# Work moved between VectorE, GpSimd, ScalarE and TensorE in the attention stage of a four-stage transformer kernel

**Profile.** How to read it: one execution, slowest core, us unless ns; L and a number is a source line. 1 busy time by engine, 2 the same in 40 slices (tenths; PEclk the granted TensorE clock), 3 DMA queues, 4 the chain that set the end, 5 groups by cost and what they waited for, 6 DMA issues and landing times. The chain is left out here.

```text
span 1419.4 us, 21388 instructions
## 1 busy us (share of the span) xinstructions
PE 1070.4 (75%) x7246; PEld 567.3 (40%) x7247; DVE 892.3 (63%) x1596; ACT 602.9 (42%) x988; POOL 540.5 (38%) x356
## 2 busy tenths in 40 slices
PE   4730698888667778798889888889735999999930
PEld 2410344333224444454444444443312565555610
DVE  3897799999569997998867884445301222222225
ACT  1664366666346655665545544321101332323310
POOL 1101112223124555456434644525664224066335
PEclk8875899999857779799999999999967999999975
DMA  8220320101199210000000000013354544477438
GB/s 306 112 86 33 135 100 36 54 36 54 32 300 391 83 20 1 31 12 9 16 16 1 1 16 16 1 60 122 134 193 144 182 152 147 162 255 239 143 107 270
DMA packets 87429, 149.24 MB, mean 105 GB/s; under 512 B 23232, under 2 KB 41408, under 8 KB 86464
## 3 DMA queue, kind: packets, MB, share of 16 engines
q1 hardware_dynamic: 68896, 108.34, 22.2%
q10 hardware_dynamic: 13344, 23.21, 5.1%
q0 software_dynamic: 5120, 16.78, 3.6%
HBM read 92.46 MB, written 55.85 MB: 104 GB/s over the span
## 5 line engine op out<-in xcount | busy, mean ns | idle before, releaser
L1193 POOL TENSOR_TENSOR routed_place<-routed_place 128x1024 bf16<-128x1024 f32 (+1 forms) x128 | 192.7, 1526 | 207.3 <-PE mid_psO L954 168.7
L1465 DVE TENSOR_REDUCE mid_mx<-mid_psM 128x1 f32<-128x512 f32 x256 | 167.2, 683 | 55.1 <-PE mid_psM L929 53.4
L1308 ACT ACTIVATE routed_place<-mid_psS 128x512 f32<-128x512 f32 x256 | 149.5, 600 | 91.1 <-PE mid_psS L938 89.3
L1723 POOL TENSOR_TENSOR routed_place<-routed_place 128x3840 bf16<-128x3840 f32 x16 | 105.4, 6584 | 166.0 <-DMA routed_place<-in_w2T 166.0
L929 PE MATMUL mid_psM<-mid_KT,routed_place 96*128 96x512 bf16 x256 | 113.8, 447 | 26.5 <-DVE mid_mx L1465 25.7
L547 PE MATMUL ffn_psG<-first_wgv,ffn_hqT 128*128 128x512 bf16 x512 | 120.2, 386 | 15.2 <-DVE ffn_u L715 13.7
L1016 PE MATMUL mid_psW<-routed_place 128*128 128x512 bf16 (+1 forms) x432 | 102.2, 388 | 9.5 <-DVE mid_sg L1535 9.2
L1936 DVE TENSOR_TENSOR moe_hT<-moe_psH,moe_hT 128x256 bf16<-128x256 f32 x40 | 17.0, 425 | 145.8 <-ACT moe_hT L1891 145.8
L938 PE MATMUL mid_psS<-routed_place,mid_KT 98*128 98x512 bf16 x256 | 107.4, 423 | 0.0
L1834 PE MATMUL moe_psY<-routed_place,moe_hT 128*128 x360 | 88.5, 390 | 6.5 <-issue 3.7
L1478 DVE TENSOR_TENSOR routed_place<-routed_place 128x640 bf16<-128x640 f32 x64 | 86.0, 1346 | 5.0 <-ACT routed_place L1308 3.9
(11 more groups left out here) (236 smaller groups left out, 2154.7 us busy)
## 6 DMA issues: line engine op xcount, KB each, us to landing
tokens_sorted<-mid_hT SPq DMA_DIRECT2D x12, 1024.0 KB, 14.0
routed_place<-in_w1T SPq DMA_DIRECT2D x16, 704.0 KB, 4.9
routed_place<-in_w3T SPq DMA_DIRECT2D x16, 704.0 KB, 6.9
moe_xin<-tokens_sorted ACTq DMA_DIRECT2D x40, 256.0 KB, 2.7
experts_out<-moe_y ACTq DMA_DIRECT2D x40, 256.0 KB, 3.6
first_raw<-in_w_gvT SPq DMA_DIRECT2D x4, 2048.0 KB, 14.6
experts_out<-mid_hT SPq DMA_DIRECT2D x8, 1024.0 KB, 13.1
routed_place<-in_w2T SPq DMA_DIRECT2D x16, 512.0 KB, 8.1
```

The lines of the kernel that those rows point to most:

```text
L1193: pool.tensor_tensor(E_lo[n % 2][:, c0:c1], E[n % 3][:, c0:c1], E_hi[n % 3][:, c0:c1], ALU.subtract).then_inc(s_elp, 1)
L1308: act.activation(E[n % 3][:, j * CH:(j + 1) * CH], psS[q % 3][:], ACT.Exp, scale=HEAD_SCALE).then_inc(s_e, 1)
L1465: dve.tensor_reduce(mx[:, h, i:i + 1], psM[n % 2][:], AX.X, ALU.max, negate=True).then_inc(s_mx, 1)
L1723: pool.tensor_tensor(r.wlo[:, slot, 0:main], r.w[:, slot, 0:main], r.whi[:, slot, 0:main], ALU.subtract).then_inc(r.s_lo, 1)
```

**Starting point.**

- time, median of 3: 1421.47 us (1414.54 to 1426.44)
- the profiled execution: 1421.17 us, span 1419.4 us
- PE / DVE / ACT / POOL busy: 1070.4 / 892.3 / 602.9 / 540.5 us
- the middle stage's heads: about 423 to 868 us of the span
- its tail, to the last residual: about 868 to 1072 us
- DVE row maxima, L1465: 256 of 683 ns
- DVE low exponentials, L1478: 64 of 1346 ns
- DVE normalising, L1487 and L1488 (470 to 870 us): 385 and 475 ns a head
- POOL gate product L1202, low half of it L1207 (470 to 870 us): 1272 and 1197 ns
- POOL low halves of expert weights, L1723: 16 of 6584 ns

**Reference program.**

```python
x = x + tanh(g_xattn[0]) * L0_xattn(layernorm(x), ctx, ...)
x = x + tanh(g_ffn[0])   * L0_ffn(layernorm(x), ...)          # quantised, 2048 hidden
x = x + tanh(g_xattn[1]) * L1_xattn(layernorm(x), ctx, ctx, Wc, bc)
x = x + tanh(g_ffn[1])   * L1_ffn(layernorm(x), gate_w, w1, w2, w3, sw1, sw2, sw3)

# L1_xattn: 16 heads of 32, keys and values in 4 groups of 4 heads, S = 512
scores = einsum('bghsd,bgtd->bghst', qh, kh) / sqrt(32)
out = einsum('bghst,bgtd->bghsd', softmax(scores), vh)
return out @ Wc.T + bc

# L1_ffn: top 2 of 16 experts (352 wide) for each token, and one shared SwiGLU (704 wide)
h = silu(t @ sw1.T) * (t @ sw3.T);  z = h @ sw2.T
```

**Change tried.** In the middle stage:

- GpSimd does the low half of the exponentials in three pieces (batch 0, VectorE keeps 640 columns) or four pieces of 512 (later batches, VectorE none); their buffers are three in place of two. GpSimd also does the low half of q, the two halves of the negated maxima, and normalises the heads' outputs; VectorE keeps the reciprocal.
- ScalarE normalises q (four activations a group).
- The gate product of the shared expert is made by VectorE from PSUM (the copy by ScalarE and the product on GpSimd are gone); in the tail, VectorE also does the last batch's low halves, and the low halves of the first two experts' weights.
- The bias of the projection is added by one matmul with 2 rows instead of an addition on GpSimd.
- Units are given to other slots: in batches 1, 2, 3 of the loop there were 4, 12 and 12 units, now 6, 7 and 11; the tail had 8 + 12 units, now 12 + 12. Two of the down products of the last batch but one move behind the ranks.
- A fourth PSUM bank serves the end of the tail; the routed stage's first two token loads are issued at its end.
- In the stage before, GpSimd's split of a weight piece waits for VectorE's product of that step.

```diff
-    POOL_END = 11 * CH // 4
+    FIRST_LO = (0, CH, 2 * CH, 11 * CH // 4)
+    LATER_LO = (0, CH, 2 * CH, 3 * CH, 4 * CH)
...
+        SHARED_AT = {1: {10: (0, 0), 11: (0, 1), 12: (0, 2), 13: (0, 3), 14: (0, 4), 15: (0, 5)},
+                     2: {0: (0, 6), 5: (0, 7), 6: (0, 8), 7: (0, 9), 8: (0, 10), 9: (0, 11), 11: (0, 12), 12: (0, 13),
+                         13: (0, 14), 14: (0, 15), 15: (1, 0)},
+                     3: {0: (1, 1, 2), 5: (1, 3, 4), 6: (1, 5, 6), 7: (1, 7, 8), 8: (1, 9), 9: (1, 10), 10: (1, 11),
+                         12: (1, 12), 13: (1, 13), 14: (1, 14), 15: (1, 15)}}
...
@@ TensorE: projection @@
+                nc.tensor.matmul(bank[:], k.onesb[0:2, :], bcr[:], start=True, stop=False)
...
@@ TensorE: a slot @@
-                for j in range(TB):
+                for j in range(2):
                     if ahead:
                         scores(n + 2, j)
                     if peak:
                         maximum(G + AHEAD, h, j)
...
+                for w in work[0:1]:
+                    wide(*w, psW)
+                if ahead:
+                    scores(n + 2, 2)
+                if peak:
+                    maximum(G + AHEAD, h, 2)
+                values(n, 0)
+                values(n, 1)
...
+                if ahead:
+                    scores(n + 2, 3)
+                if peak:
+                    maximum(G + AHEAD, h, 3)
+                values(n, 2)
+                values(n, 3)
...
@@ TensorE: the end of the tail @@
-            down(last - 1, 2, psS[0])
-            down(last - 1, 3, psS[1])
             pe.wait_ge(s_mx, TB * NH)
             pe.wait_ge(s_both, 1)
             nc.tensor.matmul(psR, k.below[:], both, start=True, stop=True)
             nc.tensor.matmul(psC, k.onesb[:], both, start=True, stop=True).then_inc(s_rank, 1)
+            down(last - 1, 2, psS[1])
+            down(last - 1, 3, psS[2])
             for u in range(UPS):
-                unit(last, u, (psW, psS[0], psS[1])[u % 3])
+                unit(last, u, (psW, psS[0], psS[1], psS[2])[u % 4])
...
@@ GpSimd @@
+                if n >= 3:
+                    pool.wait_ge(s_pv, n - 2)
+                ends = FIRST_LO if n < HEADS else LATER_LO
+                for j, (c0, c1) in enumerate(zip(ends, ends[1:])):
+                    pool.wait_ge(s_e, TB * n + 1 + j)
+                    pool.tensor_tensor(E_lo[n % 3][:, c0:c1], E[n % 3][:, c0:c1], E_hi[n % 3][:, c0:c1], ALU.subtract).then_inc(s_elp, 1)
...
+            def normalise(n):
...
+                pool.tensor_tensor(sm[:], raw[:, n % 4, :, 0:HD], raw[:, n % 4, :, HD + 2:VW], ALU.add).then_inc(s_add, 1)
...
+                pool.tensor_tensor(att[:, :, h * HD:(h + 1) * HD], sm[:], rs[:, n % 4, :].unsqueeze(2).broadcast_to((P, TB, HD)),
+                                   ALU.mult).then_inc(s_att, 1)
...
-            def hidden(b, m):
...
-                pool.tensor_tensor(h32[0:width, :], sg[0:width, :], bv[0:width, :], ALU.mult).then_inc(s_h, 1)
...
@@ GpSimd: a slot @@
+                if settled(b, s) is not None:
+                    hidden_lo(settled(b, s), len(SC) - 1)
+                for done in finished(n):
+                    normalise(done)
...
+                lows_of(wides(b, s))
+                if h == 1 and G + 3 < NG:
+                    split_q(G + 3)
+                if 1 <= n and n + 1 < NH:
+                    lower_exps(n + 1)
+                if h == HPG - 1 and G + AHEAD < NG:
+                    negative_maxima(G + AHEAD)
...
@@ GpSimd: the scatter @@
-                if t in (4, 8, 12):
-                    hidden(last, t // 4 + 2)
-                    hidden_lo(last, t // 4 + 2)
...
@@ ScalarE @@
+                    act.activation(qn[:, i, :], k.X[:, t, P * g:P * (g + 1)], ACT.Identity, scale=rstd[:, t:t + 1],
+                                   bias=mrstd[:, t:t + 1]).then_inc(s_qn, 1)
...
-                    act.activation(bv[0:width, :], bank[0:width, :], ACT.Copy, scale=0.5).then_inc(s_wa, 1)
...
@@ VectorE @@
+                    dve.scalar_tensor_tensor(h32[0:width, :], bank[0:width, :], 0.5, sg[0:width, :], ALU.mult, ALU.mult).then_inc(s_wd, 1)
...
@@ the stage before, GpSimd @@
                 pool.wait_ge(s_hi, i + 1)
+                pool.wait_ge(s_u, 4 * (i + FIRST + 1))
```

More of the change, by code:

```diff
@@ L868, in attend_and_share, with settled, lows @@
         u_at, w_at, w_read = {}, {}, {}
-        def wides(b, s):
[L872 to L880, removed]
+        SHARED_AT = {1: {10: (0, 0), 11: (0, 1), 12: (0, 2), 13: (0, 3), 14: (0, 4), 15: (0, 5)},
[4 rows of a table added]
+        def wides(b, s):
+            work = [("project", b - 1, s - 1)] if b and 1 <= s < 5 else []
+            m, *units = SHARED_AT.get(b, {}).get(s, (0,))
+            return work + [("unit", m, u) for u in units]
+        def settled(b, s):
+            return {(2, 10): 0, (3, 11): 1}.get((b, s))
+        def lows(n):
+            return 3 * min(n, HEADS) + 4 * max(n - HEADS, 0)
         def finished(n):
@@ L1049, in slot @@
                         maximum(G + AHEAD, h, j)
[L1050 to L1060, removed]
+                for w in work[0:1]:
[6 more added lines that the diff above has]
+                values(n, 1)
+                if h < 2 and G + 1 < NG:
+                    turn_max(G + 1, h)
+                if h >= 2 and G + 3 < NG:
+                    turn_q(G + 3, h - 2)
+                if ahead:
[4 more added lines that the diff above has]
+                values(n, 3)
                 if b and s < TB:
                     turn_att(b - 1, s)
+                if b and 6 <= s < 6 + TB:
+                    prep(b - 1, s - 6)
                 if b and 7 <= s < 7 + TB:
-                    prep(b - 1, s - 7)
-                if b and 8 <= s < 8 + TB:
-                    logits(b - 1, s - 8)
+                    logits(b - 1, s - 7)
                 for w in work[1:]:
@@ L1091, in _ @@
             turn_att(last, 0)
-            unit(last - 1, 4, psW)
+            unit(last - 1, 0, psW)
             turn_att(last, 1)
@@ L1096, in _ @@
             project(last, 1, psS[1])
+            unit(last - 1, 1, psS[2])
             turn_att(last, 3)
[L1098 to L1102, removed]
+            project(last, 2, psW)
+            unit(last - 1, 2, psS[0])
+            project(last, 3, psS[1])
+            unit(last - 1, 3, psS[2])
+            unit(last - 1, 4, psW)
+            unit(last - 1, 5, psS[0])
             prep(last, 0)
-            unit(last - 1, 8, psS[2])
+            unit(last - 1, 6, psS[1])
+            logits(last, 0)
             prep(last, 1)
-            logits(last, 0)
-            unit(last - 1, 9, psW)
+            unit(last - 1, 7, psS[2])
+            logits(last, 1)
             prep(last, 2)
-            logits(last, 1)
-            unit(last - 1, 10, psS[0])
+            unit(last - 1, 8, psW)
+            logits(last, 2)
             prep(last, 3)
-            logits(last, 2)
-            unit(last - 1, 11, psS[1])
+            unit(last - 1, 9, psS[0])
             logits(last, 3)
-            down(last - 1, 0, psS[2])
-            down(last - 1, 1, psW)
-            down(last - 1, 2, psS[0])
-            down(last - 1, 3, psS[1])
+            unit(last - 1, 10, psS[1])
+            unit(last - 1, 11, psS[2])
+            down(last - 1, 0, psW)
+            down(last - 1, 1, psS[0])
             pe.wait_ge(s_mx, TB * NH)
@@ L1217, in deviation, with lows_of @@
                 pool.tensor_tensor(rstd[:, ts], vpe[:, ts], k.mhalf[:, ts], ALU.pow).then_inc(s_rstd, 1)
-            def odd(work):
+            def lows_of(work):
                 for kind, b, u in work:
[L1221 to L1225, removed]
+                    if kind == "unit" and 0 < u < UPS and u % 2 == 0:
+                        hidden_lo(b, u // 2 - 1)
             pool.wait_ge(s_vpe, 1)
@@ L1387, in slot @@
                     exps(n + 2, 2)
+                if h < 2 and G + 1 < NG:
+                    turned_max(G + 1, h)
+                if h >= 2 and G + 3 < NG:
+                    turned_q(G + 3, h - 2)
+                if ahead:
                     exps(n + 2, 3)
@@ L1417, in _ @@
             aT_hi(last, 0)
-            up_read(last - 1, 4)
+            up_read(last - 1, 0)
             aT_hi(last, 1)
@@ L1560, in slot @@
                 for done in finished(n):
-                    normalise(done)
-                if h == 0 and G + 3 < NG:
-                    norm_q(G + 3)
+                    inverse(done)
+                if n + 1 < HEADS:
+                    lower_exps(n + 1)
                 if b and s == 5:
@@ L1636, in _ @@
             dve.tensor_tensor(prob, logit[:], wide(top[:]), ALU.subtract).then_inc(s_shift, 1)
-            shared_residual(last - 1, 0)
+            silu(last - 1, 9)
             dve.wait_ge(s_ex, 1)
@@ L1641, in _ @@
             link(dve.tensor_tensor(prob, prob, wide(top[:]), ALU.mult))
-            shared_residual(last - 1, 1)
+            silu(last - 1, 10)
```

(25 more changed lines are left out.)

354 lines of the change are left out of this document (164 added, 190 removed).

**Predicted.** The prediction took VectorE as the first batch's limit, VectorE and TensorE as near it later, and GpSimd's work between scatters as delaying the end; 19 + 32 - 2 + 26 = 75 us off, about 1347 us, range 1315 to 1385.

**Outcome.** Faster: a run takes 6.0% less time than it did.

The changed kernel takes 1335.97 us (1331.46 to 1342.15, 4 runs) against 1418.03 us before (4 runs): ratio 0.9402, 95% interval 0.937 to 0.9435. The profiled execution has a span of 1337.3 us against 1419.4.

What follows compares the result with a forecast made beforehand.

Steps and rivals of the forecast that it cites:

- its two terms for the heads: Middle stage's heads: first batch minus 19 us, the other three batches minus 32 us.
- Behind the ranks, 26 us were forecast: Ranks to stage end: without GpSimd's products the scatter sets 57 to 60 us in place of 85, minus 26.
- a few us either way: The barrier, the earlier token loads and the later pieces in the stage before, left out of the sum.
- The first batch, 19 us forecast: Middle stage, first batch: VectorE limits; with work taken off it, about 88 us at a somewhat better clock, minus 19.
- The later batches, 32 us forecast: Middle stage, other three batches: GpSimd becomes the limit at 6.3 us a head; 306 us in place of 338.
- the 2.6: Shared units moved between the later batches: 2.6 us of TensorE's work each, giving 84, 77 and 92 us.
- The tail to the ranks, plus 2 us forecast: Tail before the ranks: four more units, 10 us, while two down products, 8 us, move behind: plus 2.
- The side it did not take: Later batches: GpSimd's small pieces take 8.5 us a head, three batches 408 us, the whole about 1448; slower 0.03.

**Why the prediction was right, and where it was not.**

The prediction was 1347 us in a range of 1315 to 1385; the kernel took 1335.97 us, against 1418.03 before. The time and the two places that it comes from were right; the reason given for the larger one was wrong in the main. That its two terms for the heads came out near, 19 us for 17.9 and 32 for 38.6, is in good part luck, as most of it came from a cause that they did not hold.

The main cause of the outcome is that work on GpSimd stopped holding up the others: its long subtractions had held up VectorE, the chain of the shared expert's gate products through ScalarE's copy and GpSimd's product had held up TensorE in the heads (its waits for that chain in the last two batches fell from 19.8 to 7.1 us when both were taken out; which of the two counted is not shown), and GpSimd's gate products between the scatters had held up TensorE at the end. Of the 56.5 us that the heads gave, single steps from the kernel before show 34.8: 13.9 by cutting GpSimd's subtraction of 1024 columns in two, 6.2 by moving VectorE's own subtraction later in its slot, 14.7 by making the gate products on VectorE from PSUM. The stretch behind the ranks gave 27.5 more, and with the last batch's gate products and low halves alone moved off GpSimd the kernel before took 1391.07 us. Moving the heads' normalising, the splits and the low exponentials from VectorE to GpSimd, the step that the prediction built on, brought next to nothing together with the third buffer: 1335.97 us with both, 1334.99 with neither.

- **Behind the ranks, 26 us were forecast, and 22.6 or 27.5 measured, by where the stretch is taken to end.** The forecast's 85 us ended at the last addition to the residual; there it is 85.3 before and 62.7 after. To the first product of the routed stage it is 97.6 and 70.0. The other 4.9 us lie between the two, where TensorE stood 12.30 us before, the last of it for the first load of scattered tokens, and stands 7.37 us after. The change issues the first two of these loads at the end of the stage instead of after the barrier, and they had landed by 991.85 us of the span, ahead of the last addition. The forecast counted this among a few us either way. The cause that it gave held: GpSimd made gate products and low halves ahead of and between its 32 scatters, and TensorE waited 23.61 us for the last of them. With those of the last batch alone moved to VectorE, in the kernel before, the stretch to the routed stage took 66.0 us and the kernel 1391.07 (ratio 0.9784, 0.9727 to 0.9842), with the heads as before. This part is shown. What the step had wrong is what would limit then. It named the scatter, and the last scatter did land 58 us after the ranks (988.41 us of the span), within the forecast's 57 to 60; but TensorE was busy 60.39 of the 70.0 us, two down products more than before among it (9.08 us), and the residual was finished after the scatter.
- **The first batch, 19 us forecast, 17.9 measured; the mechanism was wrong in the main.** The step read "VectorE is the limit", which held, and took the cure to be the work that leaves it. With that work put back on VectorE (normalising, splits, 640 columns of each low exponential) the batch took 83.4 us, and with two buffers again 80.3, against 79.4 in the changed kernel and 97.2 before. What the step missed is that a part of VectorE's 94 busy us was waiting inside instructions: its 128x640 subtraction took 1708 ns beside GpSimd's 1024-column one, 1205 ns when that alone was cut in 512 columns, and 825 ns when it also stood later in the slot, 14 us less in the 16 heads of the batch. The cut alone took batch 0 from 97.2 to 86.8 us, the later place to 85.2. The Trainium skill (GPSIMD Engine Reference, Specifications) says that GpSimd shares its SBUF interfaces with VectorE, with contention for VectorE instructions that have two SBUF inputs or run in a 2-port perf mode. The trace agrees as far as two inputs go: the subtraction has two, while the maximum, whose input lies in PSUM, took 680 to 682 ns in all three kernels, and the reciprocal, with one SBUF input, 162 to 166. A 128x16 cast with one SBUF input took 1225, 1002 and 699 ns; no run here shows in which mode it ran.
- **One part of the first batch may be what the forecast meant.** The step from 85.2 us to the 80.3 with two buffers and the attention work on VectorE holds, among other things, the norm of q, which left VectorE for ScalarE and was never put back. It was 4.5 us of VectorE's work in batch 0 of the kernel before, and VectorE was still 81.2 of 85.2 us busy. TensorE's slot order, which changed in the same step, had no effect on this batch (83.2 us in its old form, 83.4 in its new one). This is argued, not shown. The row of the norm in the kernel before:

```profile
L1451 DVE TENSOR_SCALAR mid_qn<-kept_X,kept_mv,mid_rstd 128x128 f32<-128x128 f32 x16 | 4.5, 343 | 0.1
```

- **The later batches, 32 us forecast, 38.6 measured; "GpSimd becomes the limit there" was wrong.** GpSimd was busy 5.4 us a head there, where 6.3 were forecast; 2048 columns took it 4.2 us, where 4.4 were. Batch 2 ran with TensorE busy 112.69 of 119.60 us at 0.99 clock. With a quarter of the low exponentials taken off GpSimd again the kernel took 1328.91 us and its heads 414.1 in place of 422.1, so GpSimd seems to have stood near the limit but behind TensorE; the intervals of the two ratios overlap.
- **By parts,** the heads went from 478.6 us to 464.7 with GpSimd's subtraction cut, 458.5 with VectorE's moved too, 443.8 with the gate products from PSUM too, and 422.1 with everything. Of the last 21.7, the attention pieces on GpSimd and the third buffer together are 2.6 (the heads took 424.7 us with neither). Of the 19.1 that are left, the new places of the units are 7.2, most of which the tail pays back. Some 12 us stay open: the norm of q on ScalarE, the bias by matmul, and what else differs, which were not run by themselves. The bias is no small thing: its additions on GpSimd took 1659 ns each, 12 of them from 470 to 870 us of the kernel before.
- **The borders of the batches were placed too early.** The step put the end of the heads at 868 us by the clock of the windows; the readouts put it at 914. The third and fourth batch were 145.8 and 122.0 us, not 112 and 116, and the sum over batches came out near only because what was missing in one stood in the tail. Two small slips are in the sum besides: three batches of 101 us make 303, not 306, and a unit lasts 2.75 us in the row that the 2.6 was taken from, though units in a chain start 2.6 us apart.
- **The tail to the ranks, plus 2 us forecast, minus 3.2 measured.** Four units more and two down products fewer are about even, as forecast. With the units in their old places the changed kernel took 64.4 us there in place of 69.1. Making the gate products on VectorE from PSUM, in the kernel before with the subtraction cut and moved, took 6 us off this stretch (73.8 to 67.7), which the forecast did not count.
- **The side it did not take** was that GpSimd's small pieces take 8.5 us a head. They did not: batches 1 to 3 took 7.3 us a head.

Two parts of the change cancel: with the attention pieces back on VectorE and two buffers for the low exponentials, the kernel took 1334.99 us (1333.12 to 1337.66), the changed one 1335.97 (1331.46 to 1342.15). TensorE's slot order had no effect that shows either: with the attention pieces on VectorE and three buffers, the kernel took 1340.72 us with the old order and 1342.22 with the new one.

The granted clock rose along: TensorE did 361 and 356 us of full-speed work in the heads before and after, but at 0.78 in batch 0 before, with TensorE busy 77% of the time, and at 0.89, busy 80%, after; in batch 1 it rose from 0.87 to 0.97. The busy time fell from 403.0 to 369.5 us by it and by the four units that moved to the tail. The forecast said a somewhat better clock for the first batch and took full speed for TensorE's work in the later ones, where 0.97 to 0.99 was granted; that work did not enter the sum, since GpSimd's stood above it.

**What to carry to other kernels.**

- A busy VectorE is not always a VectorE with too much work. Compare the mean of one form across stretches. Here a subtraction with two SBUF inputs stood at twice its best duration beside GpSimd's long one, and a shorter GpSimd instruction and another place in the order halved it, with no work moved. Try that first, and look at the neighbours too, which can take over a part of the waiting.
- Look first at what an engine in strict order does between other things. The last batch's products and low halves, moved off GpSimd from before and between 32 scatters to VectorE, which was busy 20.7 of 97.6 us there, were worth 29 us, a third of the whole gain. Work that crosses several engines (copy, product, low half) was worth shortening even where none was full: 14.7 us in the heads.
- A wait that is removed shows the next limit, which need not be the one that was named. Say to which event a stretch runs, and add up TensorE's own work in it before another engine is taken for the limit.
- Cut a trace at events that the program counts (the n-th readout), not at round times, before a sum is made by stages.

**What the runs showed of the hardware that I had not expected.**

- VectorE's 128x640 subtraction with two SBUF inputs took 825 ns or 1708 ns on average in one and the same stretch, by nothing but the length of GpSimd's neighbouring instruction and its own place in VectorE's order. The waiting can also move: VectorE's first normalising instruction, of 128x128, took 257 ns in batch 0 of the kernel before, 455 with the subtraction cut and moved, and 703 in the changed kernel with the attention pieces back on VectorE. A 128x16 cast took 1225 ns in batch 0 of the kernel before and 244 ns in that last one. In the kernel before, a 128x128 product that began at 700.67 us, 0.23 us into a GpSimd subtraction, took 1.87 us, where the mean in batch 0 was 0.29:

```profile
700.67 1.87 DVE L1488 TENSOR_TENSOR mid_att<-mid_sm,mid_rs 128x128 f32<-128x128 f32 x1
```

```profile
700.44 2.78 POOL L1193 TENSOR_TENSOR routed_place<-routed_place 128x1024 bf16<-128x1024 f32 x2
```

- GpSimd was held up far less: in batch 0 its 512-column piece took 1038 to 1079 ns in the changed kernel and, with two or three buffers, in those with attention back on VectorE, 1102 with TensorE's old slot order, 1104 ns in the kernel before with its subtraction cut and VectorE's moved, and 1241 ns where only the cut was made and VectorE's still stood first in its slot.
- The cost of the pieces on GpSimd was small. 1024 columns took 1898 ns in batch 0 of the kernel before, two pieces of 512 in the changed kernel 2 x 1040: 0.18 us more. Where only the cut was made they took 2 x 1241, 0.58 us more, and VectorE's subtraction had 0.50 us less.
